# Attention results of two experts as three full blocks of 128 columns

**Trace summary.** The page is one execution under the profiler, slowest core; times in us unless marked ns, Lnnn a source line. Parts: engine busy times, 40 slices in busy tenths (PEclk is TensorE's granted clock), DMA queues, the critical chain, the costliest instruction groups (busy, mean ns, idle before and its releaser), DMA issues. The chain is left out here.

```text
span 4878.2 us, 131144 instructions
## 1 busy us (share of the span) xinstructions
PE 4200.1 (86%) x47982; PEld 3236.2 (66%) x47982; DVE 3777.6 (77%) x8936; ACT 3252.2 (67%) x9686; POOL 1197.9 (25%) x1752
## 2 busy tenths in 40 slices
PE   4888888888888888888888888888888888886998
PEld 2666766666666666666666666666666677664776
DVE  5888777777888888878777787777777878875665
ACT  3777766666677777767666777666666777763343
POOL 1222222222222222222222222222222222221222
PEclk7999899999999999999999998999999999997999
DMA  5112221111111222211111122211111112223664
GB/s 186 29 45 50 51 51 49 45 45 47 47 31 43 51 51 51 51 48 47 45 47 32 38 50 51 51 49 47 47 45 45 27 47 51 51 51 125 215 221 166
DMA packets 245908, 307.21 MB, mean 63 GB/s; under 512 B 56425, under 2 KB 223891, under 8 KB 235650
## 3 DMA queue, kind: packets, MB, share of 16 engines
q1 hardware_dynamic: 221794, 227.65, 18.0%
q10 hardware_dynamic: 4608, 38.73, 2.5%
q0 software_dynamic: 18912, 32.58, 1.9%
HBM read 127.06 MB, written 43.10 MB: 35 GB/s over the span
## 5 line engine op out<-in xcount | busy, mean ns | idle before, releaser
L813 ACT ACTIVATE p_s<-bank,smin 128x128 f32<-128x128 f32 (+1 forms) x6144 | 1850.5, 383 | 279.9 <-DVE smin L902 241.7
L902 DVE TENSOR_REDUCE smin<-bank 128x3 f32<-128x384 f32 (+1 forms) x2048 | 1160.3, 567 | 333.2 <-PE bank L685 233.5
L699 PE MATMUL bank<-ident_s,p_s 69*69 69x69 f32 (+1 forms) x9216 | 1127.1, 251 | 259.1 <-DVE pt_f L908 237.1
L908 DVE TENSOR_TENSOR pt_f<-bank,pt_f 128x384 f16<-128x384 f32 (+1 forms) x2048 | 1142.5, 560 | 81.0 <-ACT pt_f L804 78.0
L699 PEld LDWEIGHTS bank<-ident_s,p_s 69*69 69x69 f32 (+1 forms) x9216 | 831.8, 146 | 447.4 <-issue 274.8
L804 ACT CAST pt_f<-bank 128x384 f16<-128x384 f32 (+1 forms) x2048 | 1043.2, 509 | 126.3 <-PE bank L699 124.1
L237 PE MATMUL bank<-v_f,pt_f 69*69 69x33 f16 (+1 forms) x18432 | 904.6, 185 | 0.0
L237 PEld LDWEIGHTS bank<-v_f,pt_f 69*69 69x69 f16 (+1 forms) x18432 | 849.0, 112 | 33.8 <-issue 8.6
L680 PE MATMUL bank<-masks_s,mask_id_s 128*128 128x384 f16 (+1 forms) x2048 | 700.5, 342 | 38.7 <-DVE qt_f L873 24.4
L685 PE MATMUL bank<-stacks_f 128*128 128x256 f16 (+3 forms) x4096 | 705.7, 254 | 0.0
L842 POOL TENSOR_TENSOR o_e<-o_raw 128x192 f32<-128x192 f32 (+1 forms) x512 | 307.6, 601 | 1331.9 <-DVE o_raw L895 1331.9
(11 more groups left out here) (117 smaller groups left out, 4671.7 us busy)
## 6 DMA issues: line engine op xcount, KB each, us to landing
stacks_f<-qt_f SPq DMA_DIRECT2D x768, 73.9 KB, 2.1
stacks_f<-kt_f SPq DMA_DIRECT2D x1536, 36.9 KB, 2.1
wx_t<-wx_d SPq DMA_DIRECT2D x36, 1344.0 KB
x_raw<-x_t_dram ACTq DMA_DIRECT2D x32, 1182.0 KB
rec_t<-rec_d SPq DMA_DIRECT2D x36, 678.0 KB
v_f<-v_f SPq DMA_DIRECT2D x64, 213.5 KB
rec_d<-fill_s SPq DMA_DIRECT2D x5, 678.0 KB, 4.1
stacks_f<-w_dram SPq DMA_DIRECT2D x2, 1536.0 KB
```

The costliest lines, as they stand in the source:

```text
L699: mm = nc.tensor.transpose(bank[T_BANK + u % TR][0:nk, b * nk:b * nk + rows], p_slot(u)[:, b * nk:b * nk + nk], ident_s[0:rows, 0:rows])
L813: ins = nc.scalar.activation(p_slot(s)[:, j * kn:j * kn + kn], bank[s % SR][0:rows, j * kn:j * kn + kn], ACT.Exp, scale=-1.0, bias=smin[0: ...
L902: nc.vector.tensor_reduce(least, ps, AX_X, ALU.min).then_inc(S["min_ready"], 1)
L908: nc.vector.tensor_tensor(pt[0:nk, u % PR, 1, 0:n], bank[T_BANK + u % TR][0:nk, 0:n], pt[0:nk, u % PR, 0, 0:n], ALU.subtract).then_inc(S[" ...
```

**Starting point.**

- median of 3 runs: 4870.62 us (4845.26 to 10006.08)
- profiled execution: 4880.06 us, span 4878.2 us
- TensorE busy: 4200.1 us (86%)
- VectorE busy: 3777.6 us (77%)
- ScalarE busy: 3252.2 us (67%)
- GpSimd busy: 1197.9 us (25%)
- gate products: 2560, 462.3 us

**Task.**

```python
for e in range(4):
    ...
    o = softmax(scores) @ v                # [tokens, 192]
    outs.append(o @ wo[e].T)
fused = concatenate(outs, axis=-1)         # [tokens, 768]
return silu(fused @ w_gate.T) * (fused @ w_up.T)
```

**Patch.** Four experts of 192 columns are 768 columns, six full blocks of 128: three blocks for experts 0 and 1, three for 2 and 3. A block takes three products a tile (high by high, low by high, high by low), 18 in all for 20. The turns come at steps 41, 44, 47 and 73, 76, 79 (before: at 25, 41, 57, 73 and each three steps later), and the list is 82 steps long for 79. The products of blocks 0 to 2 stand at the four places in the list, those of block 3 at step 77, those of 4 and 5 behind the loop. GpSimd's doubled columns are gone; its results lie in the memory of the feed-forward weights `w2_s`, for which the prologue waits until these weights have been stored.

```diff
-        wgu_s = sb1("wgu_s", [128, 2, 2 * E, 2 * D], F16)
+        wgu_s = sb1("wgu_s", [128, 2, OB, 2 * D], F16)
...
-        o_e = sb1("o_e", [128, 2, 4, 256])
+        o_e = w2_s[:].rearrange("p s e m d -> p (s e m d)").bitcast(F32)[:, 0:2 * 4 * 2 * D].rearrange(
+            "p (b t d) -> p b t d", b=2, t=4)
...
                 sp.dma_start(x_raw, x_t[1]).then_inc(x_in, 16)
+                sp.wait_ge(wx_out, 16 * (3 * E + 2))
...
-        OT_STEP, OT_GAP, OT_HI, OT_LO = 25, 3, 1, 2
+        OT_STEP, OT_GAP, OT_HI, OT_LO = 41, 3, 1, 2
...
-        PIPE = 16 * (E - 1) + OT_STEP + OT_GAP + OT_LO + 1
+        GU_LATE = 77
+        PIPE = UNITS // 2 + OT_STEP + 2 * OT_GAP + OT_LO + 1
...
-            e, left = divmod(s - OT_STEP, 16)
-            return (e, left // OT_GAP) if 0 <= e < E and left in (0, OT_GAP) else None
+            e, left = divmod(s - OT_STEP, UNITS // 2)
+            return (e, left // OT_GAP) if 0 <= e < 2 and left in (0, OT_GAP, 2 * OT_GAP) else None
...
-                    def gate_up(tt, experts):
+                    def gate_up(tt, b):
 
                         _, _, c0, rows = tile_of(tt)
-                        passes = [(ot[:, e, zi, c0:c0 + rows], wgu_s[:, s, 2 * e + blk, :])
-                                  for e in range(E) for s, blk, zi in D_PASSES]
-                        for n in range(len(D_PASSES) * experts[0], len(D_PASSES) * (experts[-1] + 1)):
-                            mm = nc.tensor.matmul(bank[GU_BANKS[tt]][0:rows, 0:2 * D], *passes[n],
-                                                  start=(n == 0), stop=(n == len(passes) - 1))
+                        for s, zi in ((0, 0), (0, 1), (1, 0)):
+                            mm = nc.tensor.matmul(bank[GU_BANKS[tt]][0:rows, 0:2 * D], ot[:, b, zi, c0:c0 + rows],
+                                                  wgu_s[:, s, b, :], start=(b == 0 and s == zi == 0),
+                                                  stop=(b == OB - 1 and s == 1))
                         return mm
...
-                            gate_up(tt, range(0, E - 1))
+                            for b in range(OB // 2):
+                                gate_up(tt, b)
+                        if s == GU_LATE:
+                            pe.wait_ge(S["ot_lo"], 4)
+                            for tt in range(4):
+                                gate_up(tt, 3)
 
 
                     turn(pe, z, "z1_ready", Z1_BANK, "z1t_mm")
-                    pe.wait_ge(S["ot_lo"], 2 * E)
+                    pe.wait_ge(S["ot_lo"], 5)
                     for tt in range(4):
-                        gate_up(tt, range(E - 1, E)).then_inc(S["gu_mm"], 1)
+                        gate_up(tt, 4)
+                    pe.wait_ge(S["ot_lo"], 6)
+                    for tt in range(4):
+                        gate_up(tt, 5).then_inc(S["gu_mm"], 1)
...
-                        if gp == 1:
-
-                            twice = o[:, :, D:256].rearrange("p t (h d) -> p t h d", d=HD)
-                            nc.gpsimd.tensor_tensor(twice, mine[:, :, 2:HG], rcp[:, :, 2:HG].broadcast_to(
-                                [rows, PAIR, HG - 2, HD]), ALU.mult).then_inc(S["o_twice"], 1)
-                            pool.wait_ge(S["o_twice"], 2 * e + half + 1)
```

More of the change, by code:

```diff
@@ L40 @@
 QKP = E * D // 128
+OB = E * D // 128
+TERMS = ((0, 0), (1, 0), (1, 1), (2, 1), (3, 2), (4, 2), (4, 3), (5, 3))
 KS, QS = 3, 2
@@ L150, in vit_layer @@
         kt = kt_f[:, 0:2 * QKP * TP].rearrange("p (g s t) -> p g s t", s=2, g=QKP)
-        ot = qt_f[:].rearrange("p (e c t) -> p e c t", e=E, c=3)
+        ot = qt_f[:].rearrange("p (b c t) -> p b c t", b=OB, c=2)
         kst = stacks_f[:, 0:KS * HG * TP].rearrange("p (b h t) -> p b h t", b=KS, h=HG)
@@ L195, in vit_layer @@
             proj_mm proj_hi proj_lo v_dup stacked0 stacked1 stacked2 scores_mm min_ready p_ready pt_mm pt_hi pt_lo pv_mm
-            o_copied o_summed o_rcp_ready o_twice o_ready ot_mm ot_hi ot_lo gu_mm sig_ready dve_own h_moved
+            o_copied o_summed o_rcp_ready o_ready ot_mm ot_hi ot_lo gu_mm sig_ready dve_own h_moved
             tail_ready lg_mm lg_read onehot_ready pos_mm pos_read pos_ready x_hi x_lo""".split()
@@ L206, in vit_layer @@
         merge_b = kt_f[0:KB].bitcast(F32)
-        wo_raw = merge_a[:, 0:DB * E * 256].rearrange("p (k e i) -> p k e i", k=DB, e=E)
+        wo_raw = merge_a[:, 0:DB * E * 256].rearrange("p (k m i) -> p k m i", k=DB, m=2 * E)
         wgu_raw = merge_b[:, 0:G * 2 * D].rearrange("p (g n) -> p g n", g=G)
@@ L431, in _ @@
                                          scale=scale).then_inc(split_hi, 1)
-                for g in range(2 * E):
+                for g in range(OB):
                     act.wait_ge(merge_mm, g + 1)
@@ L450, in _ @@
                                                    op1=ALU.subtract).then_inc(split_lo, 1)
-                dve.wait_ge(split_hi, len(splits) + 2 * E + 1)
+                dve.wait_ge(split_hi, len(splits) + OB + 1)
                 nc.vector.tensor_tensor(x_s[:, 1], x_raw, x_s[:, 0], ALU.subtract).then_inc(split_lo, 1)
@@ L463, in _ @@
                 pe.wait_ge(const_in, 16 * 2)
[L464 to L468, removed]
+                for g in range(OB):
+                    parts = [(m, e, k) for m, (b, e) in enumerate(TERMS) if b == g for k in range(DB)]
+                    for n, (m, e, k) in enumerate(parts):
+                        mm = nc.tensor.matmul(bank[g][:, 0:2 * D], wo_raw[:, k, m, :], wgu_raw[:, e * DB + k, :],
+                                              start=(n == 0), stop=(n == len(parts) - 1))
                     mm.then_inc(merge_mm, 1)
@@ L551, in last_group_of_queries @@
         def last_group_of_queries(e):
-            last = (3 * (e + 1) - 1) // 2
-            return max(g for g in range(G) if place_of(g)[0] <= last)
+            return G // 2 * e + G // 2 - 1
         SR, TR = 3, 3
@@ L725, in turn_o @@
                     def turn_o(e, blk):
-                        pe.wait_ge(S["o_ready"], 4 * e + 4)
-                        if 2 * e + blk > 0:
-                            pe.wait_ge(S["ot_lo"], 2 * e + blk)
+                        pe.wait_ge(S["o_ready"], G * e + G)
+                        if 3 * e + blk > 0:
+                            pe.wait_ge(S["ot_lo"], 3 * e + blk)
                         if e == 0:
@@ L734, in turn_o @@
                             mm = nc.tensor.transpose(bank[OT_BANK][:, c0:c0 + rows],
-                                                     o_e[0:rows, e % 2, tt, 128 * blk:128 * blk + 128],
+                                                     o_e[0:rows, e, tt, 128 * blk:128 * blk + 128],
                                                      ident_s[0:rows, 0:rows])
                         mm.then_inc(S["ot_mm"], 1)
-                    def gate_up(tt, experts):
+                    def gate_up(tt, b):
                         _, _, c0, rows = tile_of(tt)
-                        passes = [(ot[:, e, zi, c0:c0 + rows], wgu_s[:, s, 2 * e + blk, :])
-                                  for e in range(E) for s, blk, zi in D_PASSES]
-                        for n in range(len(D_PASSES) * experts[0], len(D_PASSES) * (experts[-1] + 1)):
-                            mm = nc.tensor.matmul(bank[GU_BANKS[tt]][0:rows, 0:2 * D], *passes[n],
-                                                  start=(n == 0), stop=(n == len(passes) - 1))
+                        for s, zi in ((0, 0), (0, 1), (1, 0)):
+                            mm = nc.tensor.matmul(bank[GU_BANKS[tt]][0:rows, 0:2 * D], ot[:, b, zi, c0:c0 + rows],
+                                                  wgu_s[:, s, b, :], start=(b == 0 and s == zi == 0),
+                                                  stop=(b == OB - 1 and s == 1))
                         return mm
@@ L767, in _ @@
                             if tt == 0:
-                                pe.wait_ge(S["ot_lo"], 2 * (E - 1))
+                                pe.wait_ge(S["ot_lo"], 3)
                             if tt < SR:
@@ L820, in _ @@
                                 act.wait_ge(S[f"stacked{g % 3}"], stacks_done(g))
-                            act.wait_ge(S["ot_mm"], 2 * e + blk + 1)
-                            nc.scalar.copy(ot[:, e, 2 * blk, :], bank[OT_BANK][:, 0:TP]
+                            act.wait_ge(S["ot_mm"], 3 * e + blk + 1)
+                            nc.scalar.copy(ot[:, 3 * e + blk, 0, :], bank[OT_BANK][:, 0:TP]
                                            ).then_inc(S["ot_hi"], 1)
@@ L835, in divide @@
                         half, g = w % 2, w // 2
-                        e, gp, rows = g // 2, g % 2, ROWS[half]
-                        o = o_e[0:rows, e % 2, 2 * half:2 * half + 2]
+                        e, gp, rows = g // 4, g % 4, ROWS[half]
+                        o = o_e[0:rows, e, 2 * half:2 * half + 2]
                         mine = o[:, :, KB * gp:KB * gp + KB].rearrange("p t (h d) -> p t h d", d=HD)
```

(11 more changed lines are left out.)

**Effect.** Run time went down by 2.6%.

The kernel with the change took 4740.75 us (median of 10 runs, 4721.66 to 4750.29), the kernel before 4872.13 us beside it: a ratio of 0.9736 with a 95% interval of 0.9715 to 0.9757. It is 131 us faster, and lies outside the range of 4820 to 4910 us.

The account below looks back on a forecast made before the run. ScalarE was taken to fill the time in the units (35.8 of 37 us). Units and tail net -0.2 us a step, -6 us over 32 steps, and the prologue -1 us, giving 4862 us, range 4820 to 4910.

Parts of the forecast that it names:

- ScalarE's share of three turns: Among the 64 attention units: three turns fewer there, each a ScalarE copy of 0.49 us, gain 1.5 us a step.
- The tail: Behind the units: the first finished gate bank, on which VectorE's closing chain hangs, comes later, costing about 1.3 us a step.
- the first gate bank: In the tail: first finished gate bank at about 2105.1 us, where it stood at 2103.6 in the kernel before.
- 0.9 was forecast: In the tail: VectorE's normalisation, ended at 2099.15 us before, moves up by perhaps 0.9 us through six fewer products ahead.
- What follows it up to that bank: Tail from about 2098.3 us: subtraction 0.6, turn 0.3, 12 products 2.0, last turn and z's 1.2, 15 products 2.5 us.
- The strongest rival: Tail: TensorE's new pause drops its clock, 24 late products take 0.32 us each, 3.6 us a step: 4980 us; slower 0.06.
- the eight products saved: In each step: eight fewer TensorE products are no further gain where that engine isn't last.
- the prologue's wait for the stores: In the prologue: the wait for the stores of the weights should end before the prologue's other work does.

**Why the prediction was wrong.**

The forecast was 4862 us, 4820 to 4910: 1.5 us a step gained among the units, 1.3 us lost again in the tail, and nothing else of weight. The change took 131 us off.

**The main cause of the gain was not in the sum: TensorE's pauses among the units, and the clock that fell behind them.** In the kernel before, TensorE stood still for 0.87 to 1.24 us at four places of the 64 units, at the first expert's first turn in step 25 and behind the late subtractions of units 30, 46 and 62, and there the granted clock dropped from 2.4 to 1.2 GHz in part of the steps: a stretch of eight units took 13.44 us at a mean granted clock of 0.62 and 9.86 us at 1.00. With the first expert's turns put eight steps later, when their bank was free, and the late subtraction made to start at partition 0, all turns and products kept, the kernel before took 4707.81 us beside 4846.03 us, a ratio of 0.9711, which is the whole gain of the change (0.9736; 0.9715 on a second chip). The first edit alone gave 0.9882, the second alone 0.9796.

**The gain among the units was taken as ScalarE's share of three turns, 1.5 us a step.** At the full clock the units from 24 to 63 took 52.20 us before and 49.60 us after, 2.6 us less. With both kinds of pause taken out and all eight turns kept, the kernel before took 50.35 us there. So 1.85 us of the 2.6 are waits, one of which stood in the list before: the first turn waited 27.7 us in 32 steps, 0.87 us each, for VectorE to empty the bank that it shared with the patch embedding. The fewer turns have the other 0.75 us, half of what was forecast for them. The step that failed was to price a turn by its copy on the busiest engine and to put what TensorE waited for around the turns, and the clock behind these waits, at nothing: 1.85 and 2.7 us a step.

**The tail was to cost 1.3 us a step; it cost 0.65 us.** The mechanism was as said: TensorE came early to the first turn of the tail and then waited 1.31 us for the subtraction behind VectorE's normalisation, and the first gate bank ended later. From unit 63 to the end it is 22.32 us after and, in steps without a fall of the clock, 21.67 us before. The term was mis-sized because the step that was read had its first gate products at the lower clock (3.83 us for 15), and that clock was carried over into the tail of after, where nine products took 1.62 us: counted from the first gate product, the normalisation ended after 9.2 us for 11.7 in the step that was read, 2.5 us sooner where 0.9 was forecast. What follows it up to that bank was sized rightly, 6.5 us for 6.6. (The forecast put the end of that bank at 2105.1 us on the timeline; its items add up to 2104.9, and only that gives its 1.3 us.)

**The clock was looked at on one side only.** The strongest rival was a new pause that would drop it in the tail, 3.6 us a step. That did not come: the 24 late products took 4.07 us, 0.170 us each. That the falls which the kernel before already had might go was not asked, though the timeline that was read showed one: products at 0.255 us where 0.168 was the rule. From unit 24 on, the falls cost the kernel before 2.7 us a step (mean less fastest step of each stretch) and the kernel after nothing: 85 us of the 141 between the two profiled executions. The Trainium skill, in "TensorE: Matmul & The Clock Gate", section Terms, puts the loss at the time spent throttled times the share of the clock that is withheld; by it the 546 - 351 = 195 us fewer at half clock in the whole program would be an estimated 98 us, and the stretches show 85.

**Why the subtraction was late.** On partitions 64 to 127, between neighbours that start at partition 0, it began 31 ns behind the end of the instruction before it, and the next one 31 ns behind its own; started at partition 0, full or half in height, it began 79 ns before that end. Together with its own time (572 ns, 501 on all partitions at the same place) this is 0.29 us. The Trainium skill, in "VectorE: DVE Perf Modes", section "Two Vector instructions with no wait between them", says that an instruction whose operands start in another group of 32 partitions than the last ones did starts only when every earlier one has finished; the trace agrees. In the kernel before this delay ended in a stop of TensorE for 0.91 us. Put back into the kernel after it cost 0.25 us a step and no fall of the clock: a turn stood there, and TensorE's pause was 0.39 us. So the delay alone does not explain the gain; with the pause that nothing filled it does, as far as these two kernels show.

**What was right.** That the eight products saved are hardly a gain: with twenty products a tile put back, the kernel after kept a ratio of 0.9721 to the kernel before, and its trace shows 0.32 us a step for them, 10 us in all. That the prologue's wait for the stores costs nothing: the loop's first copy on ScalarE starts at 90.3 us before and 90.1 us after. Fewer turns among the units (0.75 us a step less) and the longer tail (0.8 us more) nearly cancel once the pauses are out of both kernels, as the forecast had it with 1.5 and 1.3 us: the balance was right, and both sizes were too large.

What stays open is how the 2.7 us divide between the two kinds of pause, and why a pause brings the clock down in some steps and not in others. The two edits alone gain 55 and 99 us, together 138, and each moves the falls of the other: with the first turns moved alone, the falls behind unit 47 went too, though the pause there stayed.

**What to carry to other kernels.**

When a change moves work among the steps of a tight pipeline, list the waits that this work has now, and count each as a gain if it moves; here moving a turn away from a wait of 0.87 us a step was worth 55 us, and the eight products a step that were saved 10 us. Compare a repeated stretch between the steps of one trace before predicting: where it takes 9.9 us in some steps and 13.4 us in others, the clock is a term, and whatever fills or removes the pause ahead of it can win it back. Price a stretch from a step without such a fall. Give neighbouring instructions of VectorE the same start partition, even if that means working on twice the rows.

**What the runs showed of the hardware.**

A subtraction on 128 partitions was 0.3 us cheaper in its place than the same one on the upper 64. The clock of TensorE fell behind pauses of only 0.9 us in an engine otherwise busy (0.91 us behind unit 47, 0.87 us at the shared bank), in some steps and not in others of the same timing: behind unit 47 in 10 of 32, and behind the 0.90 us of unit 31 in 2. With the late subtraction made to start at partition 0, those two pauses were 0.48 us, and the clock did not fall there in any step. But it did not fall behind unit 47 either when only the first expert's turns were put eight steps later and the 0.91 us stayed, so the length of a pause alone does not decide it.
